# Graph kernel, last stage: edge blocks as two halves of 32 destinations, with plain and z-weighted sums in column tiles of their own

## What was changed

A block is now seen as two halves of 512 edges with a destination window of 32 each (before: four groups with a window of 16). Each half has one column tile for plain sums (128 features) and one for z-weighted sums (64 features, from e1, written where e0's sums stand). Both kinds are placed into the same columns, so `acc` and `place` have one part (56 columns a block) where they had two (46 each). `prepare` makes the bases and tables that fit.

```diff
-SW = 16
-BW = 46
+SW = 32
+BW = 56
+SHB = SB // 2
...
-        m["acc"] = sb("acc", [P, 2, NP])
+        m["acc"] = sb("acc", [P, NP])
...
-                nc.vector.tensor_scalar(minus_base[:], halves_d[:, :, 0], float(NP - SW), -1.0, ALU.min, ALU.mult).then_inc(base_made, 1)
+                nc.vector.tensor_scalar(minus_base[:], halves_d[:, 0:HG:SHB, 0], float(NP - SW), -1.0, ALU.min, ALU.mult).then_inc(base_made, 1)
...
-        place = sb("place", [P, 2, 2 * BW])
+        place = sb("place", [P, 2, BW])
...
                 def sum_block(s, r):
+                    if isinstance(s, int) and s == 0:
+                        pe.wait_ge(acc_clear, 2)
                     pe.wait_ge(q_made, s + 3)
                     pe.wait_ge(edges_in[r], (s - r) * (16 // ER) + 16)
                     pe.wait_ge(part_out, s + 1)
-                    for j in range(SJ):
-                        for b in range(SB):
-                            last = nc.tensor.matmul(ps_acc[r % 2][b * 2 * SW:(b + 1) * 2 * SW, 0:F2], hot_dst[:, r % EH, b * SJ + j, :, :].rearrange("p a w -> p (a w)"),
-                                                    et[:, r, b, j, :], start=(j == 0), stop=(j == SJ - 1))
+                    for c in range(SHB * SJ):
+                        for a in range(2):
+                            for half in range(SHB):
+                                b, j, at = half * SHB + c // SJ, c % SJ, (a * SHB + half) * SW
+                                last = nc.tensor.matmul(ps_acc[r % 2][at:at + SW, 0:F2 - a * D], hot_dst[:, r % EH, b * SJ + j, a, :],
+                                                        et[:, r, b, j, a * D:F2], start=(c == 0), stop=(c == SHB * SJ - 1))
                     last.then_inc(summed, 1)
...
-                    nc.tensor.matmul(ps_turn[r % 2][:, 0:2 * BW], part[:, r % 2, :], place[:, r % 2, :], start=True, stop=True).then_inc(part_turned, 1)
+                    nc.tensor.matmul(ps_turn[r % 2][:, 0:BW], part[:, r % 2, :], place[:, r % 2, :], start=True, stop=True).then_inc(part_turned, 1)
...
+                for bank in ps_acc:
+                    nc.vector.memset(bank[P // 2:P, D:F2], 0.0).then_inc(acc_clear, 1)
...
-                    at = acc[:, :, bass.ds(base, BW)]
-                    nc.vector.tensor_tensor(at, at, ps_turn[r % 2][:, 0:2 * BW].rearrange("p (a w) -> p a w", w=BW), ALU.add).then_inc(acc_added, 1)
+                    at = acc[:, bass.ds(base, BW)]
+                    nc.vector.tensor_tensor(at, at, ps_turn[r % 2][:, 0:BW], ALU.add).then_inc(acc_added, 1)
...
-                    nc.vector.tensor_scalar(place[:, r % 2, :], m["columns"][:].rearrange("p a w -> p (a w)"), m["place_at"][:, bass.ds(s, 1)], None, ALU.is_equal).then_inc(placed, 1)
+                    nc.vector.tensor_scalar(place[:, r % 2, :], m["columns"][:], m["place_at"][:, bass.ds(s, 1)], None, ALU.is_equal).then_inc(placed, 1)
...
-                        nc.tensor.matmul(at, acc[:, 0, t * P:(t + 1) * P], m["ident"][:], start=True, stop=False)
-                        last = nc.tensor.matmul(at[:, 0:D], acc[:, 1, t * P:(t + 1) * P], m["ident"][:, D:F2], start=False, stop=True)
+                        last = nc.tensor.matmul(at, acc[:, t * P:(t + 1) * P], m["ident"][:], start=True, stop=True)
```

More of the change, by code:

```diff
@@ L102 @@
 HQ = SB * SN // HG
-assert HQ * HG == SB * SN and HQ <= P and (SN - 1) * SE == (HQ * HG - SB) * SH and HG == 2 * SB and 2 * SB * SW == P
+assert HQ * HG == SB * SN and HQ <= P and (SN - 1) * SE == (HQ * HG - SB) * SH and HG == 2 * SB and 2 * SHB * SW == P and SHB == 2
 assert (SN - 2) % ER == 0 and WN % KM == 0
@@ L127, in build @@
             bases=sb("bases", [1, SN + 2], I32),
-            place_at=sb("place_at", [P, SN]), columns=sb("columns", [P, 2, BW]),
+            place_at=sb("place_at", [P, SN]), columns=sb("columns", [P, BW]),
             rel=sb("rel", [P, SN, SB, SJ]),
@@ L207, in prepare @@
         rel_d = m["sums"][:].rearrange("p t f -> p (t f)")[0:HQ, SC * LR:SC * LR + HG * SH].rearrange("p (g k) -> p g k", k=SH)
[L208 to L212, removed]
+        minus_base, spans, widest = sb("minus_base", [HQ, HG // 2]), sb("spans", [HQ, 2, HG // 2]), sb("widest", [HQ, 2])
+        minus_first, from_first = sb("minus_first", [HQ, 2]), sb("from_first", [HQ, 2, 2, SHB, SW])
+        column_i, within_i = sb("column_i", [P, BW], I32), sb("within_i", [P, 1], I32)
+        within_p = sb("within_p", [P, 1])
         ps_last = ctx.enter_context(nc.psum_tensor("ps_last", [P, 8, P], F32))
@@ L278, in _ @@
                 nc.gpsimd.iota(t_i[:], [[1, ST]], base=0, channel_multiplier=0).then_inc(iotas, 1)
-                nc.gpsimd.iota(side_i[:], [[1, 2], [0, BW]], base=0, channel_multiplier=0).then_inc(iotas, 1)
-                nc.gpsimd.iota(column_i[:], [[0, 2], [1, BW]], base=1, channel_multiplier=0).then_inc(iotas, 1)
+                nc.gpsimd.iota(column_i[:], [[1, BW]], base=1, channel_multiplier=0).then_inc(iotas, 1)
                 nc.gpsimd.memset(minus_mid[:], -float(ST // 2)).then_inc(iotas, 1)
@@ L328, in _ @@
                 nc.vector.tensor_copy(w8[:], w8i[:]).then_inc(row_steps, 1)
-                v.wait_ge(iotas, 7)
+                v.wait_ge(iotas, 6)
                 nc.vector.tensor_scalar(in_tile[:], p_i[:], RT - 1, None, ALU.bitwise_and).then_inc(const_steps, 1)
@@ L353, in _ @@
                 nc.vector.scalar_tensor_tensor(out=m["far"][:], in0=t_sq[:], scalar=at_p[:, 7:8], in1=m["far"][:], op0=ALU.mult, op1=ALU.add).then_inc(const_steps, 1)
-                nc.vector.tensor_scalar(within_i[:, 0:1], p_i[:], SW - 1, None, ALU.bitwise_and).then_inc(const_steps, 1)
-                nc.vector.tensor_scalar(within_i[:, 1:2], p_i[:], 4, 1, ALU.logical_shift_right, ALU.bitwise_and).then_inc(const_steps, 1)
+                nc.vector.tensor_scalar(within_i[:], p_i[:], SW - 1, None, ALU.bitwise_and).then_inc(const_steps, 1)
+                v.wait_ge(const_steps, 18)
+                nc.vector.tensor_copy(within_p[:], within_i[:]).then_inc(const_steps, 1)
+                nc.vector.tensor_copy(m["columns"][:], column_i[:])
                 v.wait_ge(const_steps, 19)
[L357 to L361, removed]
                 nc.vector.tensor_scalar(m["low_spread"][:, 0:SL], m_i[:, 0:SL], at_p[:, 0:1], at_p[:, 1:2], ALU.mult, ALU.add)
@@ L404, in _ @@
                 v.wait_ge(dhalves_in, 48)
-                nc.vector.tensor_scalar(minus_base[:], halves_d[:, :, 0], float(NP - SW), -1.0, ALU.min, ALU.mult).then_inc(base_made, 1)
+                nc.vector.tensor_scalar(minus_base[:], halves_d[:, 0:HG:SHB, 0], float(NP - SW), -1.0, ALU.min, ALU.mult).then_inc(base_made, 1)
                 nc.vector.tensor_scalar(minus_first[:], halves_d[:, 0:HG:SB, 0], float(NP - BW), -1.0, ALU.min, ALU.mult).then_inc(base_made, 1)
                 v.wait_ge(base_made, 2)
-                nc.vector.tensor_tensor(from_first[:], minus_first[:].unsqueeze(2).to_broadcast([HQ, 2, SB]).unsqueeze(3).to_broadcast([HQ, 2, SB, 2 * SW]),
-                                        minus_base[:].rearrange("q (g b) -> q g b", b=SB).unsqueeze(3).to_broadcast([HQ, 2, SB, 2 * SW]), ALU.subtract).then_inc(base_made, 1)
+                for a in range(2):
+                    last = nc.vector.tensor_tensor(from_first[:, :, a, :, :], minus_first[:].unsqueeze(2).to_broadcast([HQ, 2, SHB]).unsqueeze(3).to_broadcast([HQ, 2, SHB, SW]),
+                                                   minus_base[:].rearrange("q (g b) -> q g b", b=SHB).unsqueeze(3).to_broadcast([HQ, 2, SHB, SW]), ALU.subtract)
+                last.then_inc(base_made, 1)
                 v.wait_ge(lows_made, 1)
@@ L433, in _ @@
                 nc.vector.tensor_scalar(m["bases"][:, 2:].rearrange("o (q g) -> o g q", g=2), ps_base[:, :, 0:HQ], -1.0, None, ALU.mult)
-                nc.vector.tensor_scalar(m["place_at"][:].rearrange("p (q g) -> p g q", g=2), ps_place[:, :, 0:HQ], within_p[:, 0:1], 1.0, ALU.add, ALU.add)
+                nc.vector.tensor_scalar(m["place_at"][:].rearrange("p (q g) -> p g q", g=2), ps_place[:, :, 0:HQ], within_p[:], 1.0, ALU.add, ALU.add)
                 v.wait_ge(filled, bad_zero)
                 v.wait_ge(base_made, 1)
-                nc.vector.tensor_copy(spans[:, 0, :].rearrange("q (g b) -> q g b", b=SB), from_first[:, :, :, 0]).then_inc(spans_made, 1)
-                nc.vector.tensor_tensor(spans[:, 1, :], halves_d[:, :, SH - 1], minus_base[:], ALU.add).then_inc(spans_made, 1)
+                nc.vector.tensor_copy(spans[:, 0, :].rearrange("q (g b) -> q g b", b=SHB), from_first[:, :, 0, :, 0]).then_inc(spans_made, 1)
+                nc.vector.tensor_tensor(spans[:, 1, :], halves_d[:, 1:HG:SHB, SH - 1], minus_base[:], ALU.add).then_inc(spans_made, 1)
                 v.wait_ge(spans_made, 2)
@@ L481, in _ @@
                     nc.tensor.matmul(ps_base[:, g, 0:HQ], minus_first[:, g:g + 1], m["ident"][0:HQ, 0:HQ], start=True, stop=True)
```

(8 more changed lines are left out.)

## What the kernel has to compute

```python
zmax = jnp.max(z, axis=-1, keepdims=True)
e0 = e[:, 0, :]
e1 = e[:, 1, :]
q = GAMMA * zmax[src] * e1 + e0
sum_q = jax.ops.segment_sum(q, dst, num_segments=n)
sum_ac = jax.ops.segment_sum(e1, dst, num_segments=n)
z_new = BETA * z + (1.0 - BETA) * sum_q / (sum_ac + 1e-06)
...
x = x + _L1_gnn_ref(h, edge_attr3_2x64, src, dst)
```

## Where the time went without the edit

| what | before |
|---|---|
| median of 3 runs | 1135.86 us (1135.06 to 1143.49) |
| profiled execution | 1133.25 us, span 1131.0 us |
| TensorE (PE) busy | 994.0 us, 88% |
| VectorE (DVE) busy | 850.6 us, 75% |
| ScalarE (ACT) busy | 821.8 us, 73% |
| GpSimd (POOL) busy | 505.8 us, 45% |
| 740 to 840 us | PE busy 100.00 us, granted clock 1.00, DMA share 0.89, 280 GB/s |
| 840 to 1080 us | PE busy 240.00 us, granted clock 1.00, DMA share 0.90, 283 GB/s |
| 1110 to 1131 us | PE busy 5.48 us, DVE 14.83 us |
| clear of `acc` (POOL, L1405) | 10551 ns, from 665.1 us |

### Profiler output for the unedited kernel

How to read it: one execution, slowest core, us unless ns; L and a number is a source line. 1 busy time by engine, 2 the same in 40 slices (tenths; PEclk the granted TensorE clock), 3 DMA queues, 4 the chain that set the end, 5 groups by cost and what they waited for, 6 DMA issues and landing times. The chain is left out here.

```text
span 1131.0 us, 44503 instructions
## 1 busy us (share of the span) xinstructions
PE 994.0 (88%) x14477; PEld 758.8 (67%) x14477; DVE 850.6 (75%) x3056; ACT 821.8 (73%) x1229; POOL 505.8 (45%) x652
## 2 busy tenths in 40 slices
PE   0127999999999999999999953999999999999994
PEld 0114777777777777777777753777777777777774
DVE  7977888888888888888888766656665666666567
ACT  1636888888888888888888833677777777777752
POOL 3054776666666666666662071622222222222223
PEclk9998999999999999999999976899999999999997
DMA  7415222222222222222211002989899989989822
GB/s 163 142 26 86 49 47 40 42 42 42 42 42 41 42 41 42 40 43 40 43 39 22 5 1 67 295 273 283 283 282 285 282 283 282 284 282 281 281 85 57
DMA packets 151604, 142.73 MB, mean 126 GB/s; under 512 B 30310, under 2 KB 143743, under 8 KB 151467
## 3 DMA queue, kind: packets, MB, share of 16 engines
q1 hardware_dynamic: 137226, 118.74, 34.7%
q0 software_dynamic: 12560, 21.10, 9.6%
q10 hardware_dynamic: 1781, 2.43, 1.0%
HBM read 134.44 MB, written 7.78 MB: 126 GB/s over the span
## 5 line engine op out<-in xcount | busy, mean ns | idle before, releaser
L770 POOL DMA_INDIRECT g_rows<-h_dram,g_src x360 | 344.0, 956 | 167.8 <-issue 110.8
L813 DVE TENSOR_SCALAR hot_key<-iota,w_keys 128x294 bf16<-128x294 f16 (+4 forms) x1600 | 405.6, 321 | 11.2
L876 PE MATMUL ps_counts<-hot_key,hot_src 128*128 128x294 bf16 (+3 forms) x2240 | 299.0, 272 | 1.8 <-issue 0.8
L940 ACT CAST counts<-ps_counts 128x784 f16<-128x784 f32 x320 | 261.4, 817 | 34.9 <-PE ps_counts L876 34.0
L929 ACT ACTIVATE hot_src<-ps_wsq 128x640 bf16<-128x640 f32 x320 | 226.2, 707 | 56.3 <-DVE w_keys L809 35.2
L851 PE MATMUL ps_sums<-h,counts 128*128 128x194 bf16 x1960 | 254.0, 247 | 0.6 <-ACT parts L917 0.6
L1104 ACT ACTIVATE sums<-ps_square,low_bias 128x1024 f16<-128x1024 f32 x202 | 224.9, 1113 | 16.4 <-PE ps_square L1055 12.3
L876 PEld LDWEIGHTS ps_counts<-hot_key,hot_src 128*128 128x128 bf16 x2240 | 192.4, 98 | 49.6 <-issue 12.7
L1199 POOL TENSOR_TENSOR sums<-sums,zsrc 128x128 f32<-128x128 f32 x202 | 82.0, 406 | 296.7 <-DVE zsrc L1141 296.7
L851 PEld LDWEIGHTS ps_sums<-h,counts 128*128 128x128 f16 x1960 | 165.6, 97 | 39.6 <-ACT counts L940 0.8
L1063 PEld LDWEIGHTS ps_z<-zpart,sums 128*128 128x128 f16 x4848 | 138.2, 96 | 47.5 <-issue 47.5
(11 more groups left out here) (236 smaller groups left out, 832.7 us busy)
## 6 DMA issues: line engine op xcount, KB each, us to landing
et<-in_edge_attr_2x_dram SPq DMA_DIRECT2D x202, 512.0 KB, 4.6
square<-lows_dram SPq DMA_DIRECT2D x404, 5.0 KB
g_rows<-h_dram,g_src POOLq DMA_INDIRECT x360
w_rows<-rows_dram SPq DMA_DIRECT2D x320, 10.0 KB
h_dram<-h POOLq DMA_DIRECT2D x7, 339.5 KB, 7.8
lows_dram<-lows SPq DMA_DIRECT2D x5, 402.8 KB
rows_dram<-rows SPq DMA_DIRECT2D x4, 402.8 KB
out_dram<-tmp SPq DMA_DIRECT2D x3, 512.0 KB
```

Source lines behind the costliest of these rows:

```text
L770: pool.indirect_dma_start(g_rows[:, q % 2, c, :], None, m["h3_dram"], bass.IndirectOffsetOnAxis(g_src[:, q, c:c + 1].bitcast(U32), 0)).the ...
L813: last = nc.vector.tensor_scalar(hot_key[:, i % OS, AT[j]:AT[j + 1]], iota[:, lo * T:hi * T], float(i % KM * KS), keys[:, i % 2, j:j + 1], ...
L876: last = nc.tensor.matmul(ps_counts[i % BS][:, b, (lo - b * WB) * T:(hi - b * WB) * T], hot_src[:, i % OS, j, :], hot_key[:, i % OS, at:at ...
L940: nc.scalar.copy(counts[:, half, :, i * WD:(i + 1) * WD].rearrange("p c (b d) -> p c b d", b=2), ps_counts[i % BS][:, :, 0:WB * T].rearran ...
```

## A guess before measuring

The prediction took TensorE to bound the last stage: 0.42 us more for the sums less 0.06 for the turn, net 0.36 us a block, times 202 blocks, 73 us more, giving 1209 us, range 1165 to 1245.

## On the chip

The kernel now needs 6.7% more time.

The changed kernel took 1213.32 us (median of 4 runs, 1213.09 to 1214.39), the kernel before 1135.54 us beside it. The ratio is 1.067, 95% interval 1.062 to 1.072: slower by 78 us.

The account below looks back on a forecast made before the run.

Parts of the forecast that it names:

- the block sum: TensorE's sum matmuls of each last-stage block: predicted to go from 0.58 to 1.0 us, 0.42 us more.
- the turn: TensorE's pass through `place` in each block, 0.36 us: streaming 56 columns for 92 was to give back 0.06 us.
- TensorE sets the pace in the last stage: Last stage: one block passes in 1.89 us without a gap on TensorE, while VectorE and GpSimd have slack.
- a bound by the fullest tile: Sum matmuls of a block: 8 records of 128 columns in each plain tile take up to 1.16 us.
- the lower bound: Sum matmuls of a block: 32 weight loads at 24 ns each would take 0.77 us, the least possible.
- their doubled mask and product: Last stage: VectorE's mask (316 ns) and GpSimd's product (406 ns), even doubled in elements, stay inside the block's period.
- The rival that had the added records vanish in the overlap of the tiles: Last stage: sums keep 0.58 us, `place` pass shrinks 0.14 us, 28 us back, about 1108 us; faster by over 1%: 0.05.
- the halved clear and the shorter final turn: Accumulator's clear and the final turn's dropped second matmul: beside VectorE's work, so counted as nothing.

## Looking back

### Why the time rose, and where the prediction held and missed

The main cause: the plain sums, which had been spread over four column tiles of TensorE, were packed into two. Column tiles run side by side, and within one tile the matmuls follow each other, so the fullest tile sets the time of the block sum. Before, each of the four tiles had 4 records of 128 columns a block, and the sum held 0.58 us. Now each of the two plain tiles has 8, and it holds 1.00 us. TensorE had no gap in its repeated blocks, so the 0.42 us stood in the end of each of 202 blocks: 85 us, less some 6 us from the turn, against a measured 78 us.

Three runs show it. With the z-weighted sum matmuls left out, so that half of the instructions were gone but the plain tiles as full as before, the block sum still held 1.00 us and the kernel took 1213.14 us in its faster run. With all four tiles streaming 128 columns it held 1.01 us. With all four streaming 96, the same instructions and the same total of columns as in the changed kernel, it held 0.80 us and the kernel took 1175.65 us.

The stage itself says the same, timed from the start of its first sum load to the start of its last, which leaves out whatever the stages ahead of it took:

| kernel | the fullest tile's records a block | block sum | first to last sum |
|---|---|---|---|
| before | 4 of 128 columns | 0.58 us | 381.9 us |
| changed | 8 of 128 | 1.00 us | 461.2 us |
| changed, z-weighted sums left out | 8 of 128 | 1.00 us | 460.1 us |
| changed, all tiles 128 columns | 8 of 128 | 1.01 us | 463.3 us |
| changed, all tiles 96 columns | 8 of 96 | 0.80 us | 423.3 us |
| changed, all tiles 64 columns | 8 of 64 | 0.59 us | 386.1 us |

The last kernel lost 8 of its 386.1 us in pauses inside some of its block sums, whose cause is open.

That TensorE sets the pace in the last stage held: the changed kernel's TensorE was busy 339.84 of 340 us. The prediction put the block sum at 1.0 us, between a bound by the fullest tile and one by the loads; 1.00 us was measured. The direction and the path were reasoned from rows. The choice within the bounds had no row of its own, so that it came out to the hundredth was partly luck. Four kernels now give it one: 4 records of 128 columns and 8 of 64 took 0.58 and 0.59 us, 8 of 96 took 0.80, 8 of 128 took 1.00. That fits about 0.16 us of lead-in and 0.82 ns for each column that the fullest tile streams, 105 ns for a record of 128. The single records of a block show the same directly: in one column tile they start 109 ns apart with 128 columns, 82 ns with 96 and 56 ns with 64.

The step that failed is the lower bound: "32 would take 0.77 us", worked out from 24 ns for each weight load. The loads were not at their own pace; they waited for their tiles. In the changed kernel the 32 loads did spread over 0.80 us, which looks like the bound met and isn't. In the trace before, the four loads of a round start 7 ns apart, and from the third round on the next four come 109 ns after them, the step of the tile's matmul records. With 64 columns in every tile, 32 loads took 0.49 us, and with half of the loads taken away the other 16 still stretched over 0.80 us. The forecast didn't suffer, since the fullest tile lay above that bound, but for a change that shortens the streams it would have misled: with 64 columns everywhere I expected 1173 us at the least, and 1139.36 us was measured.

The Trainium skill, in "TensorE: Matmul & The Clock Gate", section "Part 3: Packing small matmuls — row/col tiling", puts the span of a pack at the duration of one matmul plus a few ns for each further tile. By that rule, with a tile's whole stream in the place of one matmul, this case's traces agree: two further tiles added next to nothing (1.00 us without them, 1.01 us with them filled alike). A sentence of the same section says that a weight load overlaps matmuls in flight only where the row group differs. Here every operand has all 128 rows and only the column tile differs, and the loads do run under matmuls: with 64 columns everywhere 32 loads took 0.49 us within 0.65 us of matmuls. Against that sentence the measurement decides.

The turn was the term mis-sized: 0.06 us a block was given back for 56 columns instead of 92, and 0.03 us came. With the window put back to 92 columns and all else as changed, the turn's stretch was 0.37 us instead of 0.34 and the kernel took 1218.97 us. Together the sum is 0.42 less 0.03, the 0.39 us a block that the traces show, where the prediction had 0.36. Over 202 blocks the 0.03 us are 6 us; the forecast of 1209 us fell short of the measured 1213.32 us by 4.

That VectorE and GpSimd would hide their doubled mask and product held: 1.50 us a block for all of VectorE's four operations and 0.62 for GpSimd's product, under a period of 2.29. The rival that had the added records vanish in the overlap of the tiles, at 1108 us, was half right and so worth knowing: the z-weighted records did vanish. The plain ones couldn't, as they had lost half of their tiles.

That the halved clear and the shorter final turn would bring nothing held within what can be seen. The clear of the accumulator on GpSimd went from 10.55 to 5.32 us; before the change it had ended at 675.6 us, while VectorE's work on the node values went on past 692 us. After the last block sum the kernel needed 39.0 us instead of 39.5. There the chain of work that ended last runs through VectorE's reciprocals, a group every 1.26 us. Before:

```profile
1104.06 0.87 DVE sums L1238
...
1105.32 0.87 DVE sums L1238
```

After:

```profile
1195.63 0.87 DVE sums L1242
1196.89 0.87 DVE sums L1242
```

### What to carry to other kernels

Where small matmuls run in column tiles, list for each tile the columns that it streams, and price the group by the fullest tile; in these kernels neither the number of instructions nor the total of their columns said it. The split here saved useless columns in two tiles but sent all of the plain sums through the other two, and lost 78 us. And don't read the spacing of weight loads in a trace as their cost: it can be the spacing of the matmuls that they wait for.

### What the runs showed of the hardware

At a granted clock of 1.00, the busy time of the 32-column float32 weight loads, divided by their number, was 24, 25, 50 and 15 ns in four kernels that differed in how full the column tiles were (16 in 0.38 us, 32 in 0.80, 16 in 0.80, 32 in 0.49). One by one, the loads of four tiles started 7 ns apart and then stood until their tiles moved on. Two more column tiles beside two full ones, with 16 more records a block, cost nothing that the timeline shows: 1.00 us with them and without them, 1.01 us when they streamed twice the columns. The matmul records of one column tile started 109, 82 and 56 ns apart with 128, 96 and 64 columns.
